# An eigenstate layer and a feed forward on eight cores: the MLP of all groups first, then groups 0 and 1 as a pair

## The chip, the cores and the metric

The kernel runs on the 8 cores of one Trainium2 chip, with the same program on each and other rows of the data. The metric is the device time of the slowest core, in microseconds (us), as the median of 3 runs.

## What is computed

The reference, cut to what matters. `x` has 4 sequences of 2048 tokens with 256 features; all of it is float32.

```python
def _reference_tuple_inner(x, ...):            # on the layernorm of x
    xn = _layernorm(x, n1_g, n1_b)
    beta = jnp.einsum('btd,kd->btk', xn, in_proj_w)
    br, bi = (beta[..., :K], beta[..., K:])
    cr, ci = _eigenstate_fft(log_decay, frequency, br, bi)   # a causal scan with a complex decay
    ...                                                      # coupling inside the heads
    out = jnp.einsum('btk,dk->btd', eig, out_proj_w)
    h = jax.nn.sigmoid(jnp.einsum('btd,ed->bte', xn, gate_w) + gate_b) * out
    x = x + h
    x2 = _layernorm(x, n2_g, n2_b)
    hid = jax.nn.silu(jnp.einsum('btd,md->btm', x2, mlp_w1) + mlp_b1)      # 256 -> 1024
    x = x + jnp.einsum('btm,dm->btd', hid, mlp_w2) + mlp_b2                # 1024 -> 256

x = x + _layernorm(_L0_attn_ref(_layernorm(x), ...))
x = x + _layernorm(_L0_ffn_ref(_layernorm(x), ...))   # y = silu(h @ w1 + b1); x + 0.5 * (y @ w2 + b2),
                                                      # w1, w2 dequantised from int32 with a scale for each 128 rows
```

## The kernel before

Each core has 1024 tokens of its own, in 4 **groups** of 256 (two tiles of 128 rows each), and the 1024 tokens before them (the **past**), of which it needs only the state that the scan starts from. Five engines run a list of steps each, written out by hand as the tables TENSOR, SCALAR, VECTOR and POOL; a step `name:n` calls the function `name` with group, chunk or slot `n`, and every engine works through its list in order, waiting on semaphores.

The **head** of the program builds tables of sines and powers (`angles`, `half_angle_sine`, `cosine`, `spiral`, `turn_by_chunk`), reduces the past to a state (`past_sums`, `past_stats`, `scale_spiral`, `past_sum`, `past_dots`, `state`), and takes each group through this chain: `x_variance` and `norm_x` (`norm_first` for group 0), `turn_x` (transposes), `move_x`, `beta` and `gate_product` on TensorE, `rotate_in`, `scan`, `turn_back` and `join_turned` on VectorE (a rotation, the recurrence, the rotation back), `out` on TensorE, `first_residual`, `x1_variance`, `x1_factor` (GpSimd), `x1_mean`, `norm_x1` (ScalarE) and `turn_x1` (transposes).

After that each group is one **phase** of the MLP and later one of the feed forward, set by PHASES. A phase has 4 **slots** q of 256 hidden units: `up:q` on TensorE, `activate:q` on ScalarE (silu, then a rounded copy `hid_hi`), `low_hidden:q` on GpSimd (the rest, `hid_lo`) and `down:q` on TensorE. Every product of the weights is made of three fp32r matmuls, high times high, high times low and low times high (function `three`, lines 539 to 541). The hidden units have a ring of 3 buffers (RING), `up` has two halves of a PSUM tile (`ps_hid`), and `down` accumulates into one of two halves of `ps_acc`. Between MLP and feed forward of a group stand `second_residual`, `half_result`, `y_mean`, `norm_y`, `turn_y`, `plain_y`, `high_y` and `low_y`; behind the feed forward `result`, `z_mean`, `scale_z` and `finish`.

The feed forward's weights come as int32 into the buffers of the MLP's weights, `wup_raw` and `wdown_raw`, as soon as `low_wup` and `low_wdown` have read these; `dequantise` (VectorE), `high_ffn` (ScalarE) and `low_ffn` (GpSimd) turn them into high and low parts.

TensorE's clock is granted by a throttle. The table IDLE and the step `warm_in_gate` put **idle products** in front of steps: bf16 matmuls of 128x256 on a zero tile, whose results are written over. There are 129 of them: 31 and 38 ahead of `turn_x:0`, 4 ahead of `gate_product:0`, 14 ahead of `turn_x:1`, 41 ahead of `turn_x1:0` and 1 ahead of `turn_x:2`.

Of the kernel before, what the change touches and what calls it, by code (L numbers as in the profile page):

```python
# [5 lines left out]
F32 = mybir.dt.float32  # L6
# [3 lines left out]
ALU = mybir.AluOpType  # L10
# [17 lines left out]
def build(nc, D, K2, M, TOKENS):  # L28
# [41 lines left out]
    with ExitStack() as ctx:  # L70
# [7 lines left out]
        wout = sb("wout_sb", [P, D])  # L78
# [166 lines left out]
        gate_rest_made, first_normed = sem("gate_rest_made"), sem("first_normed")  # L245
        scanned_made, back_made = sem("scanned_made"), sem("back_made")
# [26 lines left out]
        PHASES = [("mlp", 0), ("mlp", 1), ("mlp", 2), ("ffn", 0), ("mlp", 3), ("ffn", 1), ("ffn", 2), ("ffn", 3)]  # L273
        Q = SLOTS * len(PHASES)
        phase_of = {what: p for p, what in enumerate(PHASES)}

        def in_order(text):
# [3 lines left out]

        TENSOR = in_order("""
            warm_in_gate:31 turn_x:0 turn_spiral:0 beta_bias:0 turn_spiral:1 gate_product:0 beta:0 past_sum:0
            turn_spiral:2 past_sum:1 turn_spiral:3 spiral_total:0 past_sum:2 past_sum:3 state_of_offset:0
            state:0 couple:0 turn_x:1 out:0 beta:1 turn_x1:0 gate_product:1 turn_x:2 up:0 beta:2 up:1 out:1
            turn_x:3 up:2 down:0 up:3 gate_product:2 turn_x1:1 beta:3 down:1 out:2 down:2 up:4 down:3 up:5 up:6
            up:7 down:4 gate_product:3 turn_x1:2 down:5 down:6 down:7 up:8 up:9 out:3 up:10 turn_y:0 up:11
            down:8 down:9 up:12 down:10 up:13 turn_x1:3 down:11 up:14 down:12 down:13 up:15 turn_y:1 up:16
            down:14 up:17 up:18 down:15 down:16 up:19 turn_y:2 down:17 up:20 down:18 up:21 down:19 up:22 up:23
            down:20 down:21 down:22 up:24 up:25 turn_y:3 down:23 up:26 down:24 up:27 up:28 down:25 down:26  # L290
            down:27 up:29 up:30 down:28 up:31""")
# [12 lines left out]
        VECTOR = in_order("""
            split_frequency:0 angles:0 angles:1 powers:0 cosine:0 spiral:0 x_variance:0 norm_first:0
# [1124 lines left out]
```

## Time and profile before

| | us |
|---|---|
| median of 3 runs (151.53 to 151.74) | 151.62 |
| the profiled execution, its own time | 151.5 |
| its span, on its slowest core (core 6) | 149.7 |
| spans of the 8 cores | 148.4 to 149.7 |
| busy: TensorE, VectorE, ScalarE, GpSimd | 139.6, 106.1, 97.3, 98.6 |

The span reaches from the first to the last instruction of a core; 1.8 us of the execution's time lie around it. Busy time is a sum over the span. A TensorE row's duration is that of a pipelined matmul, so that neighbours overlap; what one costs is the distance from its start to the next start. "f32" matmuls that are not fp32r (gate, beta, out, past sum) are recorded as two passes for each instruction.

### The profile page before, as it was taken

What the parts mean: (1) busy time and instruction counts of PE and PEld (TensorE: products, weight loads), DVE (VectorE), ACT (ScalarE), POOL (GpSimd) and SP (SyncE); (2) the same over time, 40 slices, a digit from 0 to 9 for tenths busy, and PEclk for the clock granted to TensorE, in tenths of its full rate; (3) what the DMA queues carried; (4) which work ended last, traced back from release to release, by engine and by line L of the source; (5) the groups of instructions that cost most, each with busy time, mean ns of one, the idle gap of its engine ahead of it and who ended that gap; (6) DMA issues with size and microseconds to landing.
All of it is one profiled execution on the core that took longest, in us unless ns stands there. A gap on an engine that the chain in (4) does not pass through costs nothing.

```text
span 149.7 us, 3045 instructions; the slowest of 8 cores (148.4 to 149.7 us)
## 1 busy us (share of the span) xinstructions
PE 139.6 (93%) x1077; PEld 131.0 (87%) x1077; DVE 106.1 (71%) x349; ACT 97.3 (65%) x206; POOL 98.6 (66%) x101
## 2 busy tenths in 40 slices
PE   7976998899999899999999999999999999999950
PEld 5866787688789699998999999999999999999950
DVE  3988975867999999999956507758757402948563
ACT  4195386643768593697599877696865369946820
POOL 5302968195048859998999998495756536955181
PEclk9999599999999999999999999999999999999997
DMA  3999970296000690000000000000000000200032
GB/s 13 326 290 315 314 267 10 70 245 250 2 0 0 201 346 20 2 0 4 0 0 0 4 0 0 0 4 0 2 2 4 0 0 0 73 1 0 0 114 96
DMA packets 3856, 11.15 MB, mean 74 GB/s; under 512 B 641, under 2 KB 1410, under 8 KB 3074
## 3 DMA queue, kind: packets, MB, share of 16 engines
q1 hardware_dynamic: 3698, 10.83, 23.1%
q8 instruction: 8, 0.13, 0.4%
q10 hardware_dynamic: 144, 0.13, 0.3%
q14 instruction: 6, 0.05, 0.1%
HBM read 9.91 MB, written 1.05 MB: 73 GB/s over the span
## 4 chain that ended last, share of the span: by engine, by line
PE 71%; DVE 21%; issue 2%; DMA 1%; POOL 1%; ACT 1%; DVEq 0%
PE ps_acc L539 9%; PE ps_acc L540 9%; PE ps_acc L541 9%; PE ps_hid L540 9%; PE ps_hid L539 9%; PE ps_hid L541 9%; PE ps_gate L606 3%; PE ps_T L571 3%; PE ps_hid L660 2%; PE ps_out L623 2%; DVE wup_raw L1289 2%; DVE scanned L1173 2%; PE ps_beta L593 1%; DVE turned_in L1156 1%; DMA cols_sb<-cols 1%
## 5 line engine op out<-in xcount | busy, mean ns | idle before, releaser
L512 POOL TENSOR_TENSOR hid_lo<-past,hid_hi 128x512 fp32r<-128x512 f32 x30 | 41.0, 1370 | 22.0 <-ACT hid_hi L770 21.5
L939 ACT ACTIVATE past<-ps_hid,cols_sb 128x256 f32<-128x256 f32 x62 | 25.8, 468 | 18.2 <-PE ps_hid L541 13.0
L770 ACT ACTIVATE hid_hi<-past 128x512 fp32r<-128x512 f32 x31 | 19.6, 633 | 1.0
L539 PE MATMUL ps_hid<-x1T_hi,wup_hi 128*128 128x256 f32 x64 | 18.7, 292 | 0.0
L539 PE MATMUL ps_acc<-wdown_hi,hid_hi 128*128 128x256 f32 x64 | 18.6, 291 | 0.0
L540 PE MATMUL ps_hid<-x1T_lo,wup_hi 128*128 128x256 f32 x64 | 18.1, 282 | 0.0
L541 PE MATMUL ps_hid<-x1T_hi,wup_lo 128*128 128x256 f32 x64 | 18.0, 282 | 0.0
L540 PE MATMUL ps_acc<-wdown_lo,hid_hi 128*128 128x256 f32 x64 | 18.0, 281 | 0.0
L541 PE MATMUL ps_acc<-wdown_hi,hid_lo 128*128 128x256 f32 x64 | 17.9, 280 | 0.0
L540 PE MATMUL ps_hid<-yT_lo,fup_hi 128*128 128x256 f32 x62 | 17.5, 283 | 0.0
L539 PE MATMUL ps_hid<-yT_hi,fup_hi 128*128 128x256 f32 x62 | 17.5, 282 | 0.0
L541 PE MATMUL ps_hid<-yT_hi,fup_lo 128*128 128x256 f32 x62 | 17.4, 281 | 0.0
L539 PE MATMUL ps_acc<-fdown_hi,hid_hi 128*128 128x256 f32 x54 | 15.3, 282 | 0.0
L540 PE MATMUL ps_acc<-fdown_lo,hid_hi 128*128 128x256 f32 x54 | 15.2, 281 | 0.0
L541 PE MATMUL ps_acc<-fdown_hi,hid_lo 128*128 128x256 f32 x54 | 15.1, 280 | 0.0
L539 PEld LDWEIGHTS ps_hid<-x1T_hi,wup_hi 128*128 128x128 f32 x64 | 12.1, 189 | 0.2 <-issue 0.2
L539 PEld LDWEIGHTS ps_acc<-wdown_hi,hid_hi 128*128 128x128 f32 x64 | 12.1, 189 | 0.1
L540 PEld LDWEIGHTS ps_acc<-wdown_lo,hid_hi 128*128 128x128 f32 x64 | 12.1, 189 | 0.1
L540 PEld LDWEIGHTS ps_hid<-x1T_lo,wup_hi 128*128 128x128 f32 x64 | 12.1, 188 | 0.1
L541 PEld LDWEIGHTS ps_acc<-wdown_hi,hid_lo 128*128 128x128 f32 x64 | 12.1, 189 | 0.0
L541 PEld LDWEIGHTS ps_hid<-x1T_hi,wup_lo 128*128 128x128 f32 x64 | 12.0, 188 | 0.0
L541 PEld LDWEIGHTS ps_hid<-yT_hi,fup_lo 128*128 128x128 f32 x62 | 11.7, 189 | 0.0
(229 smaller groups left out, 395.3 us busy)
## 6 DMA issues: line engine op xcount, KB each, us to landing
scales<-s SPq DMA_DIRECT2D x2, 1024.0 KB, 10.2
x_in<-x_own SPq DMA_DIRECT2D x4, 256.0 KB, 6.4
past<-x_past SPq DMA_DIRECT2D x2, 512.0 KB, 6.4
wup_raw<-w SPq DMA_DIRECT2D x1, 1024.0 KB, 9.3
wdown_raw<-w SPq DMA_DIRECT2D x1, 1024.0 KB, 12.2
wup_raw<-q SPq DMA_DIRECT2D x1, 1024.0 KB, 8.5
wdown_raw<-q SPq DMA_DIRECT2D x1, 1024.0 KB, 7.7
out<-rows_g SPq DMA_DIRECT2D x3, 256.0 KB, 2.5
```

The lines of the kernel that those rows point to most:

```text
L512: nc.gpsimd.tensor_tensor(low, plain, high.bitcast(F32), ALU.subtract).then_inc(low_done, 1)
L539: nc.tensor.matmul(dst, w_hi, a_hi, start=start, stop=False, **kw)
L540: nc.tensor.matmul(dst, w_hi, a_lo, start=False, stop=False, **kw)
L541: return nc.tensor.matmul(dst, w_lo, a_hi, start=False, stop=stop, **kw)
L571: last = nc.tensor.transpose(ps_T[:, k, t * P:(t + 1) * P], src[:, t, k * P:(k + 1) * P], ident)
L606: last = nc.tensor.matmul(ps_gate[:, t, :], xT[:, b, c, t * P:(t + 1) * P], wgate_raw[:, c, :], start=(c == 0 and t == 0), stop=False, ski ...
L623: last = nc.tensor.matmul(ps_out[:, t, :], back[:, b, 0, t * P:(t + 1) * P], wout[:, :], start=(t == 0), stop=True, skip_group_check=True)
L660: last = nc.tensor.matmul(ps_past, spiral[c][:, t * P:(t + 1) * P], past[:, c * CT + t, :], start=(c == 0 and t == 0), stop=(c == NCH - 1 ...
L770: return nc.scalar.activation(dst, src, ACT.Identity, scale=scale, bias=bias)
L939: last = nc.scalar.activation(plain[:, h, :], hidden(q, h), ACT.Silu, bias=bias[:, m:m + 1])
L1173: nc.vector.tensor_tensor_scan(scanned[:, b, :], a_val.to_broadcast([P, W]), turned_in[:, g, :], start, ALU.mult, ALU.add).then_inc(scanne ...
L1289: nc.vector.scalar_tensor_tensor(out=flat, in0=flat.bitcast(I32), scalar=-128.0, in1=scales[:, part], op0=ALU.add, op1=ALU.mult).then_inc( ...
```

## The change

PHASES is put in another order, all four MLP phases ahead of the feed forward. The feed forward's phases 4 and 5 (groups 0 and 1) become a pair: a slot of the pair has 128 hidden units for both groups, so that `up` makes 6 matmuls of 128x512 where it made 12 of 128x256, `activate` makes one silu of 128x512, and `down` adds into `ps_gate` and `ps_out`. For groups 2 and 3 `turn_y` writes to `x1T`, since `yT` holds both groups of the pair. All four tables are written anew. Of group 0 the part behind `out` is taken tile by tile (`first_tile`, `first_factor`, `first_shift`, `first_norm`, `first_turn`), and its `join_turned` is dropped: `out:0` makes two products for a tile, with `wout` and with `wout_back`, which is `wout` with its halves exchanged and the sign turned. The loads at the start become a table too, in the order that they had. The idle products number 82: 66 in one row ahead of `turn_x:0`, then 4, 2 and 1 around `gate_product:0` and `turn_spiral:0`, 2 ahead of `beta:1` and 7 ahead of `out:1`.

```diff
+            return {4: ps_gate, 5: ps_out}[p][:, :, :] if p in PAIR else ps_acc[:, p % 2, :, :]
...
-        PHASES = [("mlp", 0), ("mlp", 1), ("mlp", 2), ("ffn", 0), ("mlp", 3), ("ffn", 1), ("ffn", 2), ("ffn", 3)]
+        PHASES = [("mlp", 0), ("mlp", 1), ("mlp", 2), ("mlp", 3), ("ffn", 0), ("ffn", 1), ("ffn", 2), ("ffn", 3)]
+        PAIR = (4, 5)
...
+            return (yT_hi, yT_lo) if g < 2 else (x1T_hi, x1T_lo)
...
+            high_ffn:0 activate:2 plain_x1:1 high_x1:1 activate:3 norm_x1:2 activate:4 activate:5 high_ffn:1
...
-        IDLE = {("turn_x1", 0): 41, ("turn_x", 0): 38, ("gate_product", 0): 4, ("turn_x", 1): 14, ("turn_x",
-                2): 1}
+        IDLE = {("turn_x", 0): 66, ("gate_product", 0): 2, ("out", 1): 7, ("beta", 1): 2, ("turn_spiral", 0):
+                1}
...
+            def first_factor(t):
+
+                st = st_1[0]
+                pool.wait_ge(first_var, t + 1)
+                nc.gpsimd.tensor_tensor(st.r[:, t:t + 1], st.var[:, 0, t:t + 1], minus_half[:, 0:1],
+                                        ALU.pow).then_inc(first_factored, 1)
...
+                parts = [(0, wout), (1, wout_back)][:2 if g == 0 else 1]
                 for t in range(ST):
+                    for k, weight in parts:
+                        last = nc.tensor.matmul(ps_out[:, t, :], back[:, b, k, t * P:(t + 1) * P], weight[:, :],
+                                                start=(t == 0 and k == 0), stop=(k == len(parts) - 1),
+                                                skip_group_check=True)
...
+                if in_pair(q):
+                    m = q - SLOTS * PAIR[0]
+                    for c in range(KT):
+                        last = three(ps_hid[:, q % 2, :, :], w_hi[:, c, m * P:(m + 1) * P],
+                                     w_lo[:, c, m * P:(m + 1) * P], a_hi[:, :, c, :], a_lo[:, :, c, :],
+                                     start=(c == 0), stop=(c == KT - 1))
...
+                if s == 0 and p in PAIR:
+                    pe.wait_ge(gate_done, NG)
+                    pe.wait_ge(gated, NG)
+                elif s == 0 and p >= 2:
+                    pe.wait_ge(emptied, p - 1 if p < PAIR[0] else p - 3)
...
+                for to, of in HALVES:
+                    scaled(wout_back[of, :], ps_coupled[to, :], -0.5)
                 scaled(wout[:, :], ps_coupled, 0.5).then_inc(wout_made, 1)
...
+            def first_tile(t):
...
+                link(nc.vector.scalar_tensor_tensor(out=ps_out[:, t, :], in0=gate[:, 0, t, :], scalar=1.0,
+                                                    in1=ps_out[:, t, :], op0=ALU.add, op1=ALU.mult))
+                last = nc.vector.scalar_tensor_tensor(
+                    out=rows_g[:, 0, t, :], in0=rows_g[:, 0, t, :], scalar=st_x[0].ratio[:, to],
+                    in1=ps_out[:, t, :], op0=ALU.mult, op1=ALU.add)
...
+                link(nc.vector.bn_stats(st.raw[:, t, :], rows_g[:, 0, t, :]))
+                link(nc.vector.bn_aggr(st.mv[:, t, :], st.raw[:, t, :]))
+                nc.vector.tensor_scalar(st.var[:, 0, to], st.mv[:, t, 1:2], EPS, None, ALU.add).then_inc(first_var, 1)
```

TensorE between `out:0` and `up:0`, before (`out` writes `ps_out`, `beta` writes `ps_beta`, `gate_product` writes `ps_gate`, a transpose reads `const_sb`, `up` writes `ps_hid`):

```order
L623 MATMUL ps_out<-wout_sb,back 128x256 x2
L593 MATMUL ps_beta<-xT,win_raw 128x256 x2
L552 MATMUL ps_T<-idle_rows 128x256 x41
L571 MATMUL ps_T<-const_sb,x2n 128x128 x4
L606 MATMUL ps_gate<-wgate_raw,xT 128x256 x4
L610 MATMUL ps_gate<-gate_three,ones_three 128x256 x2
L552 MATMUL ps_T<-idle_rows 128x256
L571 MATMUL ps_T<-const_sb,rows_g 128x128 x4
L539 MATMUL ps_hid<-x1T_hi,wup_hi 128x256
```

The same stretch now, from the transposes `turn_x:2` that follow `out:0` to the first matmul of `up:0`:

```order
L600 MATMUL ps_T<-const_sb,rows_g 128x128 x4
L637 MATMUL ps_beta<-xT,win_raw 128x256 x2
L650 MATMUL ps_gate<-wgate_raw,xT 128x256 x4
L654 MATMUL ps_gate<-gate_three,ones_three 128x256 x2
L579 MATMUL ps_out<-idle_rows 128x256 x7
L669 MATMUL ps_out<-wout_sb,back 128x256 x2
L616 MATMUL ps_T<-const_sb,x2n 128x128 x4
L650 MATMUL ps_gate<-wgate_raw,xT 128x256 x4
L654 MATMUL ps_gate<-gate_three,ones_three 128x256 x2
L600 MATMUL ps_T<-const_sb,rows_g 128x128 x4
L566 MATMUL ps_hid<-x1T_hi,wup_hi 128x256
```

`beta:2`, `out:1`, `gate_product:2` and `turn_x:3` now stand ahead of `up:0`; before, they stood behind it. `gate_product:1` and `turn_x:2` stood ahead of `up:0` already.

VectorE between `turn_back:0` and the shift of group 0's second norm, now (`ps_beta` is read by `rotate_in`, `back` is written by `turn_back`, `s_shift` by `first_shift`):

```order
L1276 TENSOR_TENSOR back<-scanned,sin_t 128x256
L1243 TENSOR_TENSOR turned_in<-ps_beta,cos_t 128x256
...
L1265 SCALAR_TENSOR_TENSOR scanned<-tiny,turned_in 128x256
L1310 SCALAR_TENSOR_TENSOR ps_out<-gate,ps_out 128x256
...
L1322 TENSOR_SCALAR s_var<-s_mv 128x1
L1274 TENSOR_TENSOR back<-scanned,cos_t 128x256
L1279 TENSOR_TENSOR back<-scanned,sin_t 64x256 x2
L1327 TENSOR_SCALAR s_shift<-s_mv,s_factor 128x1
```

`rotate_in:1` and `scan:1` now stand between `turn_back:0` and the first residual, and `turn_back:1` between the two tiles' variances and `first_shift:0`; before, `first_residual:0`, `x1_variance:0` and `x1_mean:0` followed `join_turned:0` directly.

TensorE in the pair, one step `up` of phase 4, now:

```order
L566 MATMUL ps_hid<-yT_hi,fup_hi 128x512
L567 MATMUL ps_hid<-yT_lo,fup_hi 128x512
L568 MATMUL ps_hid<-yT_hi,fup_lo 128x512
L566 MATMUL ps_hid<-yT_hi,fup_hi 128x512
L567 MATMUL ps_hid<-yT_lo,fup_hi 128x512
L568 MATMUL ps_hid<-yT_hi,fup_lo 128x512
```

Each of the 8 slots of the pair has these 6 rows in place of 12 rows of 128x256; the 12 rows of its `down` are as many as before.

## Rows read from the trace of the kernel before

**Rows 1.** The cores: span and mean granted clock.
```profile
core 0: 148.4 us, clock 0.993
...
core 6: 149.7 us, clock 0.983
```

**Rows 2.** Busy time in a stretch (start:end, length, PE, PEld, DVE, ACT, POOL, clock, DMA share, GB/s).
```profile
57.12:143.00 85.88, 85.88 (x714) 85.07 (x713) 55.30 (x173) 62.82 (x127) 64.78 (x54) 1.00 0.01 4
```

**Rows 3.** The timeline of TensorE (start us, length us, engine, line, tiles, count).
```profile
6.12 4.31 PE L552 MATMUL ps_T<-idle_rows 128*128 128x256 bf16 x38
...
12.46 0.66 PE L571 MATMUL ps_T<-const_sb,rows_g 128*128 128x128 f32 x4 [2.03 <-DVE rows_g L1132]
...
31.88 4.64 PE L552 MATMUL ps_T<-idle_rows 128*128 128x256 bf16 x41
...
36.46 0.66 PE L571 MATMUL ps_T<-const_sb,x2n 128*128 128x128 f32 x4
...
39.80 0.36 PE L539 MATMUL ps_hid<-x1T_hi,wup_hi 128*128 128x256 f32 x1
...
52.08 0.63 PE L571 MATMUL ps_T<-const_sb,x2n 128*128 128x128 f32 x4 [0.48 <-ACT x2n L770]
...
57.12 0.28 PE L539 MATMUL ps_hid<-x1T_hi,wup_hi 128*128 128x256 f32 x1
```

**Rows 4.** The same timeline, two matmuls of up, 34 starts apart.
```profile
60.10 0.28 PE L540 MATMUL ps_hid<-x1T_lo,wup_hi 128*128 128x256 f32 x1
...
64.18 0.29 PE L541 MATMUL ps_hid<-x1T_hi,wup_lo 128*128 128x256 f32 x1
```

**Rows 5.** Busy time in a stretch of the head.
```profile
15.00:16.00 1.00, 1.00 (x5) 0.84 (x4) 0.96 (x7) 0.35 (x2) 1.00 (x2) 0.50 1.03 350
```

**Rows 6.** The timeline of ScalarE and VectorE in the head.
```profile
6.97 0.42 ACT L784 ACTIVATE cos_t<-spiral_tab 128x260 f32<-128x260 f32 x1 [4.22 <-DVE spiral_tab L1039]
...
8.14 0.30 DVE L1056 TENSOR_SCALAR cos_t<-cos_t 128x260 f32<-128x260 f32 x1
...
10.03 0.51 ACT L887 ACTIVATE yT_hi<-past,sp_mv 128x256 fp32r<-128x256 f32 x1
```

**Rows 7.** Busy time of VectorE alone in two stretches.
```profile
12.41:26.35 13.94, 11.20 (x63) 0.88 0.67 219
...
35.93:39.07 3.14, 2.96 (x10) 1.00 0.14 57
```

**Rows 8.** The chain of waits (start us, us, what).
```profile
25.92 0.42 DVE x2n L1117
...
29.42 0.43 DVE back L1190
...
31.21 0.71 DVE ps_out L1201
...
65.88 1.73 PE ps_gate L606 x8
67.61 0.32 PE ps_gate L610 x2
...
86.97 0.44 PE ps_T L571 x4
...
144.53 0.43 DVE rows_g L1313
...
145.82 0.27 DVE rows_g L1323
```

**Rows 9.** The timeline of the DMA queue, and the page's DMA issues.
```profile
26.81 0.33 SPq L388 DMA_DIRECT2D wup_raw<-q  x1
...
scales<-s SPq DMA_DIRECT2D x2, 1024.0 KB, 10.2
```

**Rows 10.** The timeline of VectorE, one operation at two places.
```profile
28.53 0.85 DVE L1184 TENSOR_TENSOR back<-scanned,sin_t 64x256 f32<-64x256 f32 x2
...
51.94 1.83 DVE L1184 TENSOR_TENSOR back<-scanned,sin_t 64x256 f32<-64x256 f32 x2
```

More of the change, by code:

```diff
@@ L285, in build @@
[L285 to L289, printed above, removed]
@@ L331, in build @@
-        IDLE = {("turn_x1", 0): 41, ("turn_x", 0): 38, ("gate_product", 0): 4, ("turn_x", 1): 14, ("turn_x",
-                2): 1}
+            turn_x:0 warm_in_gate:4 beta_bias:0 gate_product:0 turn_spiral:0 beta:0 turn_spiral:1 past_sum:0
+            turn_spiral:2 turn_spiral:3 past_sum:1 spiral_total:0 past_sum:2 past_sum:3 couple:0 turn_x:1
+            state_of_offset:0 state:0 beta:1 out:0 turn_x:2 beta:2 gate_product:1 out:1 turn_x1:0 gate_product:2
+            turn_x:3 up:0 up:1 up:2 down:0 beta:3 turn_x1:1 up:3 out:2 down:1 down:2 up:4 up:5 down:3
@@ new lines, in build @@
+        VECTOR = in_order("""
+            split_frequency:0 angles:0 x_variance:0 angles:1 norm_first:0 powers:0 cosine:0 past_stats:0
+            spiral:0 past_stats:1 x_variance:1 past_variance:0 turn_by_chunk:0 offsets:0 past_variance:1
+            turn_by_chunk:1 rotate_in:0 x_variance:2 x_mean:1 x_variance:3 offset_share:0 past_dots:0 x_ratio:0
+            x_mean:2 scan:0 turn_back:0 rotate_in:1 scan:1 first_tile:0 first_tile:1 turn_back:1 first_shift:0
+            join_turned:1 first_shift:1 x_ratio:1 x_mean:3 rotate_in:2 first_residual:1 low_x1:0 x1_variance:1
+            scan:2 x1_mean:1 x_ratio:2 turn_back:2 join_turned:2 dequantise:0 dequantise:1 first_residual:2
+            low_x1:1 x1_variance:2 rotate_in:3 x1_mean:2 x_ratio:3 scan:3 second_residual:0 turn_back:3
+            half_result:0 join_turned:3 low_x1:2 first_residual:3 x1_variance:3 dequantise:2 y_mean:0 x1_mean:3
+            second_residual:1 low_x1:3 dequantise:3 half_result:1 y_mean:1 low_y:0 second_residual:2 low_y:1
+            half_result:2 rest_of_z:0 y_mean:2 second_residual:3 rest_of_z:1 half_result:3 y_mean:3 rest_of_z:2
+            low_y:2 result:0 rest_of_z:3 low_y:3 result:1 z_mean:0 result:2 z_mean:1 low_hidden:30 z_mean:2
+            low_last:0 last_result:0 last_result:1 last_centre:0 last_centre:1 last_finish:0 last_finish:1""")
@@ L387, in _ @@
+            for name, n in LOADS:
+                todo[name](n)
             sp.wait_ge(wup_lod, 4)
@@ L655, in past_sum @@
             def past_sum(c):
+                if c in (1, 2):
+                    keep_busy("past_sum", c, ps_hid[:, 0, 1, :], start=False)
+                elif c == 3:
+                    keep_busy("past_sum", c, ps_out[:, 0, :])
                 pe.wait_ge(spiral_done, c + 1)
@@ L679, in state @@
             def state(_):
+                keep_busy("state", 0, ps_out[:, 0, :])
                 pe.wait_ge(dots_made, 1)
@@ L934, in activate @@
                 plain, high, _ = hidden_parts(q)
-                for h in range(2):
+                if in_pair(q):
+                    m = q - SLOTS * PAIR[0]
+                    last = nc.scalar.activation(plain.rearrange("p m n -> p (m n)"),
+                                                ps_hid[:, q % 2, :, :].rearrange("p m n -> p (m n)"), ACT.Silu,
+                                                bias=bias[:, m:m + 1])
+                for h in range(0 if in_pair(q) else 2):
                     m = 2 * (q % SLOTS) + h
```

216 lines of the change are left out of this document (131 added, 85 removed).

## The prediction

> **What bounds the kernel now.** I read the cores first. The time is that of core 6, whose span is 1.3 us longer than core 0's at a clock of 0.983 against 0.993 [rows 1]. Its profiled execution took 151.5 us, 0.1 under the median of 151.62; all sums below start from 151.5 and its span of 149.7.
>
> Next, busy time by stretches. From 57.12 to 143.0 TensorE is busy for all of 85.88 us at full clock, while VectorE has 55, ScalarE 63 and GpSimd 65 [rows 2]. So behind about 57 us only two things shorten the program: fewer or cheaper matmuls, or an earlier start of this full stretch with less work left in it. The reader is to see in the timeline of TensorE how it begins: group 0's transposes at 36.46 follow 41 idle products that filled a wait, `up:0` starts at 39.80, and there is one more wait of 0.48 at 52.08 before `up:4` at 57.12 [rows 3]. Ahead of 36.46 the chain of waits runs mostly through VectorE: the dot products with the past end at 26.34, the rotation back ends at 29.85, and the first residual starts at 31.21 [rows 8].
>
> So the question is when `up:0` comes, what TensorE has behind it by then, and whether it stays full.
>
> **The head, up to group 0.** The 66 idle products of one row cost no more than the 31 and 38 before: 38 took 4.31 us, 0.11 each [rows 3], so that the row ends about 0.3 us before the old one's 10.43, near 10. `norm_first` is then done, because `x_variance:0` moved ahead of `angles:1`; `turn_x:0` follows near 10 instead of 12.46. Little of that counts, since the next wait is elsewhere: ScalarE now does `past_sums` ahead of the sines. In the old order these sums ended at 10.03, and from the first sine to `cosine` on VectorE took 8.14 - 6.97 = 1.17 us [rows 6]. The sines now begin at 10.03, and `cosine` on VectorE at 11.2.
>
> From there VectorE works through. Old VectorE had 11.20 us of work in the 13.94 from 12.41 to the end of the dot products at 26.35 [rows 7]. The same work is due now, with `cosine` and `spiral`, which I put at 1.3 us from their old place between 8.14 and `x_variance`, and 0.5 us of gaps between linked instructions. 11.2 + 11.2 + 1.3 + 0.5 = 24.2; I take 24.5, so 1.8 earlier.
>
> From the dot products to `back` went 29.85 - 26.34 = 3.5 us; without the subtraction of 0.43 that `join_turned:0` was, it takes 3.1 [rows 8]: 27.6. `out:0` took 31.21 - 29.85 = 1.36 up to the residual, and it has four more passes at 1.73 / 8 = 0.216 [rows 8], so 2.2: 29.8. That addition is hidden, because VectorE first does `rotate_in:1` and `scan:1`, 3.14 us [rows 7], up to 30.7. The two extra copies of `wout_back` on ScalarE end before 27.6 by my count.
>
> Each `first_tile` is a residual of two instructions with statistics; the last tile of the program shows all but one of them, 145.82 - 144.53 = 1.29, and the other is like its 0.43 [rows 8], so 1.75 and 3.5 for both: 34.2. `turn_back:1` (0.85 and 0.43 [rows 8, 10]) goes ahead of `first_shift:0`: 35.5; then `join_turned:1` and `first_shift:1`: 36.1. Two norms on ScalarE with `gate_tanh:1` between end near 37.4, against 36.46 in the old trace [rows 3]. From there to `up:0` took 39.80 - 36.46 = 3.34 [rows 3]. Now `norm_x:3` stands in the way on ScalarE, and the first half of the low part suffices; I set both against each other. **`up:0` comes at 40.8, 1.0 later.** The bounds of this sum are 40.0 and 42.5.
>
> **What TensorE has behind it by then.** Work that stood behind the old `up:0` and is now done ahead of it, in the time in which idle products ran: `beta:2` and `out:1`, four passes of 0.216 each, 0.86 and 0.86; `turn_x:3`, 0.44; `gate_product:2`, 1.73 + 0.32 = 2.05 [rows 8]. That is 4.21 us. The wait of 0.48 at 52.08 [rows 3] goes too, since group 1's `back` is ready near 36 and its norm long before `up:3` ends. The full stretch thus has 4.7 us less and begins 1.0 later: -3.7. At `up:4` I expect 53.4 in place of 57.12.
>
> The first load of the feed forward's weights waits for the last `low_wup`. GpSimd now does it behind `first_factor:0`, so that the issue moves from 26.81 [rows 9] to about 34.3; the scales behind it need 10.2 us to land [rows 9], about 45. `dequantise:0` is due at 46.4 on VectorE, behind `join_turned:2`. The cover is 1.4 us; if it went, `first_residual:2`, `low_x1:1` and `up:4` behind it would be late.
>
> **The pair.** 34 starts of `up` span 64.18 - 60.10 = 4.08, 0.120 each [rows 4]. Two of them are now one of twice the columns. The trace has no fp32r matmul of 512 columns. At most it costs twice 0.120, and nothing is gained; the nearest row is a pass of the gate product, 0.216 [rows 8], which also has a fresh 128x128 f32 weight and takes nearly twice a 256-column stream. I take this: 48 x (0.240 - 0.216) = **-1.15 us**. `down` keeps its 256 columns.
>
> The other end would be that a 512-column matmul takes what one of 256 columns takes, so that all 48 dropped ones are won: 48 x 0.120 = 5.8 us. The rows speak against it: a pass of the gate product takes 1.8 times as long as a step of `up`, so that time goes with the stream and not with the count.
>
> The Trainium skill, "TensorE: Matmul & The Clock Gate", section "Back-to-back issue gap", stands near that other end: it gives a stream of weight loads and matmuls of 512 columns a sustained 131 ns each. By it the pair would gain 48 x (0.240 - 0.131) = 5.2 us and the sum be 143.5. No 512-column row is here to try it; the 120 ns of a 256-column step [rows 4] leave little room for it.
>
> **New waits.** In the four MLP phases in a row the engines are fuller than before. I followed each step to `up:16` and find covers of 0.2 to 1.4 us at `down:0`, `up:6`, `up:12` and `down:12`. The tightest is ScalarE's `norm_x1:2`, which stands ahead of `activate:4` and waits for VectorE; `gate_product:3` fills TensorE meanwhile. VectorE's own times are not firm: two half-width products of `turn_back` took 0.85 us in the head and 1.83 later, beside GpSimd's `low_hidden` [rows 10]. For that I add **1.0 us**, with 0 and 3 as bounds. `plain` steps, `low_ffn` and `result` go beside full matmul work; the tail from the last matmul is unchanged.
>
> Sum: 151.5 - 3.7 - 1.15 + 1.0 = **147.6 us**.
>
> **The rivals.**
> *TensorE waits more.* The covers above fail in two or three places, for 2 to 3 us instead of 1. For it: VectorE's solid work from 11 to 56 us. Against it: old VectorE was as full from 40 to 70 and TensorE waited little. 148.6 to 150.4.
>
> *The clock falls in the head.* 47 idle products fewer, and TensorE has waits of up to 1.3 us between the steps of `past_sum`. In the old trace it sat idle for 2.03 us ahead of 12.46 [rows 3] and the clock was 0.50, the 1.2 GHz level, at 15 [rows 5]; core 0 had less of that and was 1.3 us shorter [rows 1]. Where the fall meets `out:1`, the transposes and `gate_product:2`, it delays `up:0` by about as much: 148.7 to 149.5. The Trainium skill says in the same page, section "The HAM clock gate", that the slow clock is the default and activity releases it; by that rule any thinning of the idle products is paid for, and the trace agrees for the old gap.
>
> *Slower: VectorE becomes the bound of the MLP phases.* Place: `norm_x1:2` ahead of `activate:4` and `norm_y:1` ahead of `activate:13`, both on ScalarE and both waiting for VectorE; while they wait, no silu empties `ps_hid`, and `up` stops after two slots. Price: each rotation back and each rotation in may take 1.0 us more [rows 10]; with three groups and two such operations in each, up to 6 us, of which about 1.3 are covered. It decides from a lateness of 3.9 us beyond my 1.0, in all. Then 152 to 153.5. Against it: GpSimd is idle between its slots.
>
> *The pair gains nothing*, because a 512-column matmul costs two of 256: 148.7. *The pair gains all*, because a 512-column matmul costs one of 256: 151.5 - 3.7 - 5.8 + 1.0 = 143.0.
>
> **How the numbers follow.** Forecast, with its own range of 146.2 to 148.6: 0.57. More waits: 0.16. The clock: 0.10. Slower: 0.13. The pair gains nothing: 0.02. The pair gains all: 0.02. A change under 0.2% (0.3 us), about what can be told from none here, falls to the far end of the waits and the near end of the slower rival: 0.04. That leaves 0.83 for faster and 0.13 for slower. The range of 145.8 to 150.4 takes in the head's bounds, the pair's, the waits and the clock, and leaves out the slower rival and the pair that gains all.
>
> **What would show it.** `turn_x:0` near 10 and `cosine` near 11.2; the dot products ending near 24.5; `up:0` near 40.8 with `beta:2`, `out:1`, `gate_product:2` and `turn_x:3` ahead of it; `up:4` near 53.4; 512-column matmuls 0.216 apart; waits of TensorE behind `up:0` of 1 us in sum. Wrong I would be with a first `up` past 44, with waits over 4 us between `up:0` and `up:16`, or with a clock of 0.5 behind 35 us.

## The result, and the profile after

The changed kernel takes 150.19 us (median of four executions, 149.13 to 150.27), the kernel before 151.63: a ratio of 0.9889, with a 95% interval of 0.9844 to 0.9933. It is faster by 1.44 us where 4.0 were forecast. 150.19 lies inside the range, near its upper end; the forecast's own time, 147.6, was reached by no execution. Here and below a ratio leaves out executions that are over 1.5% above the fastest of the same kernel or in which half of the chip's cores ran at a lower clock; a median is over all.

The cores of the profiled execution (150.27 us), against [rows 1]:

```profile
core 0: 145.9 us, clock 0.996
...
core 2: 146.7 us, clock 0.999
...
core 6: 148.5 us, clock 0.988
core 7: 148.3 us, clock 0.978
```

The reader is to see two groups. Five cores (0, 1, 3, 4, 5) stand at 145.6 to 146.0, which is what the forecast meant: 147.6 less the 1.8 us around the span is 145.8. Cores 6 and 7 are 2.5 us longer, and the latest core is the time. In two other executions the latest were cores 5 and 1, and core 2, so that no core is slow by itself.

TensorE on core 6, against [rows 3]; the last two lines are the first matmul of `up:0` and the last matmul of the program:

```profile
10.17 0.60 PE L600 MATMUL ps_T<-const_sb,rows_g 128*128 128x128 f32 x4
...
18.49 1.05 PE L698 MATMUL ps_hid<-scanned,scales 128*128 128x128 f32 x4 [1.98 <-DVE scanned L1163]
19.34 1.91 PE L710 MATMUL ps_hid<-past,spiral_tab 128*128 128x256 f32 x4
...
43.24 0.36 PE L566 MATMUL ps_hid<-x1T_hi,wup_hi 128*128 128x256 f32 x1
...
142.95 0.28 PE L568 MATMUL ps_gate<-fdown_hi,x1T_lo 128*128 128x256 f32 x1
```

and on core 0, with `gate_product:0` (L650) ahead:

```profile
12.40 1.97 PE L650 MATMUL ps_gate<-wgate_raw,xT 128*128 128x256 f32 x8
...
17.22 0.68 PE L698 MATMUL ps_hid<-scanned,scales 128*128 128x128 f32 x4 [1.23 <-DVE scanned L1163]
17.74 1.09 PE L710 MATMUL ps_hid<-past,spiral_tab 128*128 128x256 f32 x4
...
40.39 0.36 PE L566 MATMUL ps_hid<-x1T_hi,wup_hi 128*128 128x256 f32 x1
...
140.10 0.28 PE L568 MATMUL ps_gate<-fdown_hi,x1T_lo 128*128 128x256 f32 x1
```

`turn_x:0` is near 10 as forecast, and `up:0` on core 0 comes at 40.39 (forecast 40.8). On core 6 it comes 2.85 us later. There TensorE waits 1.98 us for VectorE's `scanned` ahead of `turn_spiral:1`, and what follows takes one and a half to nearly two times as long: 1.05 for 0.68, 1.91 for 1.09. The windows of core 6 (columns as in [rows 2]) name the reason, against [rows 5]; the last of them answers to [rows 2]:

```profile
19.00:20.00 1.00, 1.00 (x5) 0.91 (x5) 1.00 (x9) 0.97 (x4) 0.60 (x1) 0.50 1.04 305
20.00:21.00 1.00, 1.00 (x3) 0.78 (x3) 0.97 (x3) 1.00 (x3) 1.00 (x2) 0.50 0.87 313
21.00:22.00 1.00, 1.00 (x6) 0.95 (x5) 0.93 (x4) 0.41 (x1) 0.62 (x2) 0.50 0.92 328
...
43.24:143.50 100.26, 99.83 (x770) 95.97 (x770) 63.74 (x204) 71.50 (x140) 73.51 (x62) 1.00 0.11 36
```

The clock is at 0.50, the 1.2 GHz level, from 19 to 22 us. Behind `up:0` all is well, at full clock. Of the 100.26 - 99.83 = 0.43 us without work in the last line, 0.27 stand behind the last matmul, which ends at 142.95 + 0.28 = 143.23; so TensorE waits for 0.16 us in the whole full stretch, and on every other core for 0.18. From the start of `up:0` to the end of the last matmul it is 100.0 us on all eight cores. In the kernel before it was 104.6 on all eight, with 0.5 of waits; on core 6 from 39.80 [rows 3] to the end of

```profile
144.15 0.28 PE L541 MATMUL ps_gate<-fdown_hi,x1T_lo 128*128 128x256 f32 x1
```

So the loss lies ahead of `up:0`, on core 6 ahead of 24 us.

What made `scanned` late, from the timelines of ScalarE, VectorE and GpSimd on core 6 (answering to [rows 6]):

```profile
8.91 0.42 ACT L954 ACTIVATE x1T_hi<-past 128x256 fp32r<-128x256 f32 x1 [6.15 <-DMA past<-x_past]
...
11.91 0.30 DVE L1139 TENSOR_SCALAR cos_t<-cos_t 128x260 f32<-128x260 f32 x1 [1.40 <-ACT cos_t L854]
...
13.21 1.52 DVE L1149 SCALAR_TENSOR_TENSOR scales<-scales,sin_t 64x256 f32<-64x256 f32 x1
...
13.18 1.27 POOL L497 TENSOR_TENSOR win_rows_sb<-win_rows_sb,gain_rows_sb 128x512 f32<-128x512 f32 x1 [4.62 <-DMA gain_rows_sb<-gain_rows]
```

and the same two instructions on core 0:

```profile
12.68 0.42 DVE L1149 SCALAR_TENSOR_TENSOR scales<-scales,sin_t 64x256 f32<-64x256 f32 x1
...
13.50 1.27 POOL L497 TENSOR_TENSOR win_rows_sb<-win_rows_sb,gain_rows_sb 128x512 f32<-128x512 f32 x1 [4.91 <-DMA gain_rows_sb<-gain_rows]
```

`past_sums` (L954), now ahead of the sines, starts when the first half of the past lands: 8.37 to 8.91 us on seven cores and 10.75 on core 7. The cosine follows 3.0 us behind on every core. On core 6 this brings the sine half of `spiral` (L1149) to 13.21, where GpSimd has begun `weight_rows` (L497) 0.03 us before, and it takes 1.52 in place of 0.42. On core 0 it is over when `weight_rows` begins. Core 7, the other late one, has another cause. Its past lands at 10.75, ScalarE's `move_x:0` comes late behind it, and TensorE starts `gate_product:0` at 14.77 where core 0 has 12.40:

```profile
14.77 3.09 PE L650 MATMUL ps_gate<-wgate_raw,xT 128*128 128x256 f32 x8 [0.86 <-ACT xT L836]
...
19.92 0.68 PE L698 MATMUL ps_hid<-scanned,scales 128*128 128x128 f32 x4
```

The clock is at 0.50 from 16 to 18 us, and `gate_product:0` takes 3.09 for 1.97. The cosine half of `spiral` runs into `weight_rows` there (1.09 us for 0.40), but TensorE waits for nothing ahead of `turn_spiral:1`, at 19.92: its own work is late already.

In the profile's chain of core 6 the past's landing is now a link ("DMA past<-x_past 4%"); before, no load stood in the chain with more than 1%.

Three causes could be meant by this, and the experiments are there to tell them apart: the landing of the past (A), the clock that the fewer idle products no longer hold (B), or the collision of `spiral` with `weight_rows`, which is not yet in the first expectations.

### The profile page after: what moved, and what is told of

It reads as the page before. It is cut to its first block, busy times and chain, and to the rows that moved or that the text cites. A ratio compares the mean times of both kernels' runs of the same rounds, so it can differ in the third digit from the quotient of the medians.

```text
span 148.5 us, 2865 instructions; the slowest of 8 cores (145.6 to 148.5 us)
## 1 busy us (share of the span) xinstructions
PE 136.2 (92%) x986; PEld 124.8 (84%) x986; DVE 101.7 (69%) x349; ACT 96.3 (65%) x201; POOL 98.6 (66%) x102
## 3 DMA queue, kind: packets, MB, share of 16 engines
HBM read 9.91 MB, written 1.05 MB: 74 GB/s over the span
## 4 chain that ended last, share of the span: by engine, by line
PE 70%; DVE 16%; DMA 4%; ACT 3%; issue 2%; SPq 1%; POOL 1%; DVEq 0%
PE ps_hid L566 10%; PE ps_hid L568 9%; PE ps_hid L567 9%; PE ps_acc L566 7%; PE ps_acc L567 7%; PE ps_acc L568 7%; DMA past<-x_past 4%; PE ps_hid L710 3%; PE ps_T L600 2%; PE ps_gate L568 2%; PE ps_gate L566 2%; PE ps_gate L567 2%; PE ps_out L566 1%; PE ps_out L568 1%; PE ps_out L567 1%
## 5 line engine op out<-in xcount | busy, mean ns | idle before, releaser
L539 POOL TENSOR_TENSOR hid_lo<-past,hid_hi 128x512 fp32r<-128x512 f32 x30 | 40.5, 1357 | 19.5 <-ACT hid_hi L836 19.3
L1022 ACT ACTIVATE past<-ps_hid,cols_sb 128x256 f32<-128x256 f32 x46 | 19.1, 466 | 11.7 <-PE ps_hid L568 11.6
L566 PEld LDWEIGHTS ps_hid<-x1T_hi,wup_hi 128*128 128x128 f32 x64 | 12.1, 188 | 0.7 <-issue 0.3
L566 PEld LDWEIGHTS ps_acc<-wdown_hi,hid_hi 128*128 128x128 f32 x64 | 12.1, 188 | 0.6 <-issue 0.4
L567 PEld LDWEIGHTS ps_acc<-wdown_lo,hid_hi 128*128 128x128 f32 x64 | 12.1, 188 | 0.1
L568 PEld LDWEIGHTS ps_hid<-x1T_hi,wup_lo 128*128 128x128 f32 x64 | 12.1, 189 | 0.0
L568 PEld LDWEIGHTS ps_acc<-wdown_hi,hid_lo 128*128 128x128 f32 x64 | 12.1, 189 | 0.0
L1015 ACT ACTIVATE past<-ps_hid,cols_sb 128x512 f32<-128x512 f32 x8 | 5.5, 688 | 8.6 <-PE ps_out L568 3.8
L579 PE MATMUL ps_T<-idle_rows 128*128 128x256 bf16 x66 | 9.3, 313 | 1.0 <-DVE idle_rows L1048 1.0
L836 ACT ACTIVATE x2n<-rows_g,s_shift,s_factor 128x256 f32<-128x256 f32 x8 | 4.4, 591 | 8.0 <-DVE s_shift L1327 4.9
L579 PEld LDWEIGHTS ps_T<-idle_rows 128*128 128x128 bf16 x66 | 7.3, 112 | 2.8 <-DVE idle_rows L1048 1.0
L836 ACT ACTIVATE past<-ps_T,cols_sb 128x256 f32<-128x256 f32 x16 | 8.1, 555 | 2.0 <-PE ps_T L600 1.3
L1348 DVE TENSOR_TENSOR ps_acc<-ps_acc,rows_g 128x512 f32<-128x512 f32 x4 | 2.8, 690 | 8.7 <-POOL rows_g L530 5.3
L566 PE MATMUL ps_hid<-x1T_hi,fup_hi 128*128 128x256 f32 x30 | 8.6, 286 | 0.0
```

The source lines that it names most:

```text
L539: nc.gpsimd.tensor_tensor(low, plain, high.bitcast(F32), ALU.subtract).then_inc(low_done, 1)
L566: nc.tensor.matmul(dst, w_hi, a_hi, start=start, stop=False, **kw)
L567: nc.tensor.matmul(dst, w_hi, a_lo, start=False, stop=False, **kw)
L568: return nc.tensor.matmul(dst, w_lo, a_hi, start=False, stop=stop, **kw)
L579: nc.tensor.matmul(dst, idle_rows[:, 0:P], idle_rows[:, :], start=start, stop=True, skip_group_check=not start)
L836: return nc.scalar.activation(dst, src, ACT.Identity, scale=scale, bias=bias)
```

## The experiments

Each ratio is to the kernel before, run on the same chip in the same group, with its 95% interval.

**ScalarE's order put back** (`e1_sines_first`):

```
-decay_tanh:0 past_sums:0 half_angle_sine:0 sine:0 square_sine:0 move_x:0
+decay_tanh:0 half_angle_sine:0 sine:0 square_sine:0 past_sums:0 move_x:0
```

> The changed kernel with one step moved back: on ScalarE the three sine steps stand ahead of past_sums again, as in the kernel before. Theory A (the past's landing is at the root of the head: past_sums ahead of the sines makes the cosine wait for the first half of the past, which lands between 8.4 and 10.8 us on the eight cores): the cosine comes at 10.5 to 10.7 on every core, whenever the past lands, set by powers on VectorE; x_variance:1 is then bounded by the landing of x1 near 14.3; the first up comes at 40 to 41 on all cores, their spans draw together at 145.5 to 146.3, and the time is 147.8 (147.3 to 148.4). Theory B (the thinner idle products let the clock fall to 0.5, and this alone makes the late cores late): some core still shows a clock of 0.5 for 3 to 4 us between 15 and 22, and the time is 149.5 to 150.3.

149.49 us, ratio 0.9818 (0.9779 to 0.9858). The cosine came at 10.2 to 11.0 on seven cores and at 12.1 on one, and the spans drew together, but for one core at 148.4. There another load stood in the chain (ScalarE, then TensorE, core 6):

```profile
20.73 1.06 ACT L836 ACTIVATE wup_hi<-wup_raw 128x1024 fp32r<-128x1024 f32 x1 [1.69 <-DMA wup_raw<-w]
...
22.36 3.68 PE L710 MATMUL ps_hid<-past,spiral_tab 128*128 128x256 f32 x8 [1.13 <-ACT spiral_tab L836]
```

`high_wup:0` waits for `w1` ahead of `scale_spiral:2`, and the last two `past_sum` ran at a clock of 0.50 (3.68 us; 1.97 on core 0). About half of what A expected (1.1 us by the ratios, of 2.4), and the intervals of this kernel and of the changed one still meet; three of its six executions were at 150.0 to 150.2.

**More idle products, alone and with that order** (`e2_idle_spiral`, `e3_both`): `("turn_spiral", 1): 12` added to `IDLE`.

> The changed kernel with 12 more idle products (12 x 0.108 = 1.3 us) ahead of turn_spiral:1, in the wait in which core 6 sat idle for 1.98 us and after which its clock was 0.50. Theory A: the fall goes where the wait is as long as on core 6 (there 1.6 us of half-clock matmuls are won back), but the cosine stays behind the past's landing, and a core whose past lands late has no wait there and gains nothing or loses up to 1.3 us: 149.3 to 150.6. Theory B: no core's clock falls behind 15 us, and the time is 147.5 to 148.5.

> Both edits, the sines first and 12 more idle products ahead of turn_spiral:1. Theory A: within 0.4 us of the run with the sines first alone, 147.5 to 148.5. Theory B: within 0.4 us of the run with the idle products alone. If both causes count, it is the fastest of the three, 147.3 to 147.8.

Alone 150.31 us, 0.9874 (0.9836 to 0.9912), no better than the changed kernel's 0.9889. No core's clock fell behind 18 us any more. But core 1, whose past landed at 10.16, fell at 14 to 17, as core 7 above, and was the last with 148.8; and the idle products have their price where TensorE has nothing to wait for (six cores at 146.5 to 147.3, one of them with a collision). Both edits: 149.1, 0.9819 (0.9777 to 0.9861), like the order alone. So more idle products are no remedy: they hold the clock, but filling the wait does not bring the work that was waited for. That the fall has its share in the loss is not refuted by this run.

**The landing made later** (`e5_past1_first`): `past:1 past:0` in place of `past:0 past:1` in `LOADS`.

> The changed kernel with the loads of the two halves of the past exchanged, nothing else: past_sums reads the half that now lands second. A half is 512 KB and the core moves some 300 to 380 GB/s there, so that it lands about 1.5 us later. Theory A: the cosine comes 1.5 us later on every core (near 12.9 where it was 11.4), the dot products with the past and the first up follow by nearly as much, and the time is 151.0 to 152.3. Theory B: the landing is covered, and the time stays within 0.5 us of the changed kernel's 150.2.

151.81 us, 0.9968 (0.9940 to 0.9996). `past_sums` began at 10.2 to 11.3 on all cores, `up:0` came at 42.8 to 44.8. It fits A in size; but on all eight cores an instruction of `cosine` or of `spiral` now ran into `weight_rows` as well (0.80 to 1.36 us each), and on five of them the clock fell at 14 to 18 us, as on core 7 above. So this run doesn't part landing, collision and clock.

**`w1` out of the chain as well** (`e7_wup_later`, from the sines first; again as `c_e7`):

```
-scale_spiral:1 high_wup:0 scale_spiral:2 scale_spiral:3 high_wup:1
+scale_spiral:1 scale_spiral:2 scale_spiral:3 high_wup:0 high_wup:1
```

> The sines first, and on ScalarE high_wup:0 behind scale_spiral:3 instead of ahead of scale_spiral:2. In the run with the sines first the one late core (6) had high_wup:0 wait 1.69 us for the landing of w1; behind it scale_spiral:2 and past_sum:2 were late, and the clock was 0.50 from 23 to 25 us. Theory A (loads at the root of the head, now that of w1): no core waits for w1 ahead of past_sum:2, none shows a clock of 0.5 behind 15 us, all spans lie at 145.5 to 147.0, and the time is 148.0 to 148.9 in every execution, where with the sines first it spread from 148.8 to 150.2. Theory B (the clock falls because the idle products are too few, whatever waits): some core of some execution still has a fall, and the time still spreads from 148.8 to 150.2.

> The sines first and high_wup:0 behind scale_spiral:3 once more, beside the changed kernel. Theory A: 147.5 to 148.7, and 1.2 to 2.2 us under the changed kernel. By the prediction's sum with the pair at 0.3 us instead of 1.15: 147.6 + 0.85 = 148.45.

148.39 us, 0.9778 (0.9741 to 0.9815), and 148.27, 0.9762 (0.9722 to 0.9802), here 1.3 us by the ratios under the changed kernel on the same chip. No core of the executions that the ratios count was over 147.1. The profiled executions, 152.15 and 152.44 us, are not counted; in each of them one core was at 150.3 and 150.6. There VectorE's `x_variance:0`, which the change put ahead of `angles:1`, got its rows of `x` only at 8.81 and 10.17 (6.36 on core 6 of the changed kernel), and cosine, collision and a clock of 0.50 from 15 to 20 us followed. So an order without the past's landing still hangs on that of `x`. The expected 148.45 was the prediction's sum with the pair at its measured worth; that it nearly came is luck, since the 1.0 us of waits in that sum never came (below). The expectation that no core would fall behind 15 us was wrong: three cores had 0.50 at 28 to 30 us, and `up:0` 0.9 us later than the rest.

**The same move alone** (`e11_wup_only`), beside the changed kernel (`c_after`):

> The changed kernel with only high_wup:0 moved behind scale_spiral:3; past_sums still ahead of the sines. Theory A, with the past's landing as the main root: w1 had been late by 0.52 us on one core of the changed kernel only, so that the gain is 0 to 0.5 us, and the cosine still follows the past's landing by 3.0 us. If w1's landing is the main root: most of the gain of both moves, 1.2 us or more.

> The changed kernel itself once more, beside the three others of this group. Theory A (landings at the root of the head make one or more of the eight cores late): 149.1 to 150.8, above the run with both of ScalarE's steps moved by 1.2 to 2.2 us, and the latest core of an execution is 1.5 to 3 us longer than its shortest. If the difference between the earlier groups was one of chips: within 0.4 us of that run.

150.41 us, 0.9902 (0.9869 to 0.9934): nothing, as A expected (0 to 0.5 us). The changed kernel on that chip: 149.69, 0.9849 (0.9796 to 0.9901), with two of its five counted executions at 150.3 and 151.0 and three at 148.8 to 149.1. That spread is what led to the next run. In the changed kernel's two profiles and in this one, the sine half took 1.40 to 1.55 us on seven cores of 24. Four of them lost their clock behind it and were at 148.4 to 149.0 us; three kept it, at 146.7 to 146.9. Of the other 17 only one was over 147, core 7 above. So, against the 145.6 to 146.0 us of undisturbed cores, the collision alone costs a core about 1 us, and the fall of the clock behind it some 2 us more.

**The collision alone taken away** (`e12_rows_behind_spiral`): `past_sums` stays ahead of the sines; GpSimd's `weight_rows` waits for `spiral`.

```
                 pool.wait_ge(win_rows_in, 16)
+                pool.wait_ge(spiral_made, 1)
```

> The changed kernel, past_sums still ahead of the sines, with one wait added on GpSimd: weight_rows starts only when VectorE's spiral is made. In the changed kernel, on the cores where the past lands after about 8.7 us, the spiral's sine half takes 1.4 to 1.6 us instead of 0.42 beside weight_rows; TensorE then waits 1.8 to 2.0 us, and on some of them the clock falls to 0.50. If the collision is most of what the late past costs: the sine half takes 0.42 on every core, no core waits over 1.4 us ahead of turn_spiral:1, no fall at 18 to 23 us, and the time is 148.6 to 149.4. If the landing itself is: the cosine still 3.0 us behind it, and the time within 0.4 us of the changed kernel's 149.7 to 150.2.

148.19 us, 0.9779 (0.9756 to 0.9802). On core 1 the past landed at 8.91, exactly as late as on core 6 of the changed kernel (ScalarE, VectorE, GpSimd, TensorE):

```profile
8.91 0.42 ACT L955 ACTIVATE x1T_hi<-past 128x256 fp32r<-128x256 f32 x1 [6.03 <-DMA past<-x_past]
...
13.22 0.42 DVE L1150 SCALAR_TENSOR_TENSOR scales<-scales,sin_t 64x256 f32<-64x256 f32 x1
...
13.82 1.27 POOL L498 TENSOR_TENSOR win_rows_sb<-win_rows_sb,gain_rows_sb 128x512 f32<-128x512 f32 x1 [5.20 <-DVE scales L1150]
...
17.40 0.68 PE L699 MATMUL ps_hid<-scanned,scales 128*128 128x128 f32 x4 [0.73 <-DVE scanned L1164]
...
core 1: 145.8 us, clock 0.992
```

The sine half takes 0.42, TensorE waits 0.73 instead of 1.98, the clock stays, and the core's span is 145.8 instead of 148.5. The spans of all eight were 145.3 to 146.3. This is better than I expected of it, and it turned theory A round: a landing near 9 us costs little as such (9.29 on core 3 of this run, with 146.2), and the collision that it leads to, with the fall of the clock behind it, costs nearly all.

**Side by side on one chip** (`c_after2`, the changed kernel; `e12b`, with that wait; `e14_best`, with that wait, `high_wup:0` later and 18 idle products):

> The changed kernel beside the two others of this group. If the collision of the spiral's sine half with weight_rows makes the late cores: about half of the executions at 150.1 to 151.0, with a core of 148.3 to 149.3, and the others at 148.8 to 149.2; the profiled one shows the sine half at 1.4 to 1.6 us on each core that is late behind 18 us.

> The changed kernel with weight_rows behind the spiral once more, on the same chip as the changed kernel. If the collision is the cause: 148.0 to 148.9 in every execution, at least 1.0 us under the changed kernel's median, and no core over 147.2. If the earlier difference was one of chips or of luck: within 0.4 us of the changed kernel.

> weight_rows behind the spiral, high_wup:0 behind scale_spiral:3, and the idle products ahead of out:0 and beta:2, with past_sums still ahead of the sines. If w1's landing and the later fall of the clock cost what the runs with the sines first showed: 147.4 to 148.0, and no core over 146.4. If weight_rows was all: within 0.2 us of the run with that wait alone.

150.32 us (149.96 to 150.81), 0.9882 (0.9845 to 0.9919), against 148.69 (148.25 to 150.18), 0.9785 (0.9735 to 0.9834): 1.63 us for one wait by the medians, 1.5 by the ratios, and the intervals do not meet. In the profiled execution of the changed kernel the two latest cores, both 148.4, were the two with a sine half of 1.40. One execution with the wait still had a core at 148.4, which I had not expected; in the profiled one the last core (5) was one whose past landed at 9.85, with `gate_product:0` at a clock of 0.50 from 15 us. `e14_best`: 148.99, 0.9782 (0.9731 to 0.9834), nothing more where 147.4 to 148.0 were expected. Its profiled execution (152.1 us, not in the ratio) shows the landing alone, on core 3, whose span was 150.2 (ScalarE, VectorE, TensorE):

```profile
11.76 0.42 ACT L955 ACTIVATE x1T_hi<-past 128x256 fp32r<-128x256 f32 x1 [9.19 <-DMA past<-x_past]
...
16.05 0.42 DVE L1150 SCALAR_TENSOR_TENSOR scales<-scales,sin_t 64x256 f32<-64x256 f32 x1
```

No half of `spiral` collides, but `gate_product:0` starts at 15.77 and takes 3.75 us, and the clock is at 0.50 from 15 to 21. So a very late landing still costs, without any collision, but seldom.

**What is left in the head.** From `e7_wup_later`: VectorE's `x_variance:1` behind `turn_by_chunk:1` (`e9_x1_later`), and idle products (`e8_fill`: `("out", 0): 8, ("beta", 2): 10`).

> The kernel of the run before, and on VectorE x_variance:1 behind turn_by_chunk:1 instead of ahead of past_variance:0. With the sines first every core had VectorE wait 0.4 to 1.6 us there for x1. Theory A: that wait no longer stands ahead of the spiral's turn, scanned is made 1.5 to 2.5 us earlier, and TensorE is the next to bound (its beta:0 ends near 16): the dot products and up:0 come 0.5 to 1.2 us earlier, spans 144.8 to 146.2, time 147.2 to 148.2. Theory B: no change beyond 0.2 us against the run before.

> Both moves, and idle products in two waits of TensorE: 8 ahead of out:0 (in a wait of 0.97 us) and 10 ahead of beta:2 (in one of 1.29 us). With both moves alone three cores of a profiled execution still had a clock of 0.50 at 28 to 30 us, and up:0 0.9 us later than the rest. If the clock is what is left: no fall behind 24 us, spans of 145.2 to 145.9 on nearly all cores, 147.3 to 148.0 in all, 0.3 to 0.8 under the run with both moves. If the idle products delay what they stand ahead of: no gain, or up to 0.3 us slower.

`e9_x1_later` missed: 148.52, 0.9783 (0.9743 to 0.9824). The wait for `x1`, 1.26 us on core 0, only changed its name, since the next step waited 1.48 us for ScalarE's `past_squares`:

```profile
14.69 0.17 DVE L1180 TENSOR_SCALAR sp_var<-sp_squares 128x4 f32<-128x4 f32 x1 [1.48 <-ACT yT_hi L963]
```

`turn_spiral:1` came 0.8 us earlier on core 0 (16.31 for 17.11), but the work moved behind it kept VectorE busy, and the dot products started at 23.60 for 23.25.

`e8_fill`: 148.08 us, 0.9775 (0.9727 to 0.9823). No fall, spans of 145.1 to 146.1 in the profiled execution; the fastest median of the study, but its interval covers those of the other versions near 0.978, and none of these is told apart from another.

**The pair undone** (`e4_split_pair`, from `e7_wup_later`): each `up` of the pair as two halves of 256 columns.

```
-                    for c in range(KT):
-                        last = three(ps_hid[:, q % 2, :, :], ..., a_hi[:, :, c, :], a_lo[:, :, c, :],
+                    for h in range(2):
+                        for c in range(KT):
+                            last = three(ps_hid[:, q % 2, h, :], ..., a_hi[:, h, c, :], a_lo[:, h, c, :],
```

> The kernel with the sines first and high_wup:0 later, with each matmul of 512 columns in the pair's up written as the two of 256 that it stands for (96 matmuls in place of 48), all else the same. By the pitch of the 512-column matmuls in the changed kernel's trace, 0.234 us, against 0.120 for one of 256: 48 x (0.240 - 0.234) = 0.3 us slower than the run two before. By the step of the prediction: 1.15 us slower. By a sustained 131 ns for 512 columns: 5.2 us slower.

148.57 us, 0.9811 (0.9774 to 0.9848), against 148.39: 0.2 by the medians, 0.5 by the ratios (0.0033 x 151.7), and the intervals overlap. By the times alone 5.2 us is out and 1.15 is not. The traces are sharper: from the start of `up:0` to the end of the last matmul it is 100.3 to 100.4 us on all eight cores here and 99.9 to 100.0 in `e7_wup_later`, 0.36 us apart. And two matmuls of the pair in the changed kernel, eleven starts apart (core 6),

```profile
96.70 0.40 PE L566 MATMUL ps_hid<-yT_hi,fup_hi 128*128 128x512 f32 x1
...
99.27 0.39 PE L568 MATMUL ps_hid<-yT_hi,fup_lo 128*128 128x512 f32 x1
```

give (99.27 - 96.70) / 11 = 0.234 us each, against 2 x 0.120 [rows 4], so 0.3 us for the 48. 1.15 us is not there.

**The kernel before without its own fall** (`e10_before_idle`): `("turn_x", 0): 55` in place of 38.

> The kernel before, with 17 more idle products ahead of turn_x:0 (55 in place of 38), which fill the wait of 2.03 us behind which its clock was 0.50 at 15 us on cores 4 and 6. If that fall is what makes these cores longer than the undisturbed 148.4 to 148.7: no core shows 0.5 behind 14 us, all spans lie at 148.3 to 148.9, and the time is 0.8 to 1.3 us under that of the kernel before on the same chip. If the fall costs nothing there: no change.

The spans did what was expected: no clock of 0.50, seven cores at 148.5 to 148.8 and one at 149.2. The time did not: 151.84 us, 1.0013 (0.9989 to 1.0037). In the executions counted, the time is up to 3.3 us above the longest span, where every other kernel here has 1.7 to 1.9. What lies in that rest stays open, and so does what the old fall cost in time. On a core it cost 1.1 us: `up:0` came at 39.72 and 39.80 on the two cores of the kernel before that fell (4 and 6), at 38.47 to 38.83 on its other six, and at 38.47 to 39.11 here.

## Why the prediction was right and wrong, point by point

- **Right: the head's new order and the full stretch.** On a core without a collision `up:0` comes at 40.39 (40.8 forecast), the dot products end at 24.25 (24.5) and `up:4` comes at 53.22 (53.4), all on core 0. The five undisturbed cores have the forecast span. That it fits so well is partly luck (the pair and the new waits, below).
- **Wrong, and the step that failed:** "The same work is due now, with `cosine` and `spiral`, which I put at 1.3 us from their old place". These times hold for the old place, where GpSimd was idle. I moved the work on VectorE to about 11 to 13.5 us and did not ask what GpSimd does there. The change also moves `weight_rows` ahead of `past_factor:0` on GpSimd, from 15.51 in the old trace (core 6) to 12.9 to 14.2; the prediction has no word on it. [Rows 10] held the warning (0.85 us alone, 1.83 beside GpSimd), and I used it for the MLP phases only. Its size on core 6: `turn_spiral:1` starts 1.27 us later than on core 0 (18.49 for 17.22), 1.52 - 0.42 = 1.10 of it by the sine half; and the three steps behind it at half clock, `turn_spiral:1`, `past_sum:0` and `turn_spiral:2`, take 3.41 us from start to start instead of 1.90 (18.49 to 21.90, 17.22 to 19.12), 1.51 more. Together 2.78 of the 2.85 that `up:0` is late.
- **Wrong: one core's landing taken for all.** "The sines now begin at 10.03" came from one core of one execution. They begin 1.85 us behind the landing (8.39 and 10.24 on core 0), which was 7.35 to 10.75 over the 24 cores of the changed kernel's three profiles. A late one leads to the collision where the load of `gain_rows` lands too soon for it (`weight_rows` began at 12.37 to 14.16 in the same profiles), and a very late one, 10.75 on core 7, makes `gate_product:0` late and lets the clock fall by itself. Since the time is that of the latest of eight cores, one is enough.
- **Mis-sized, and luck: the pair and the new waits.** The pair was put at -1.15 us by the pitch of the gate product, 0.216, whose passes have 256 columns and not 512; measured 0.234, which is 48 x (0.240 - 0.234) = 0.3, or 0.36 by the stretches of `e4_split_pair`. The new waits were put at +1.0 us; TensorE waits for 0.16 to 0.18 behind `up:0`. The two errors, 0.8 each, cancel. The rival by "TensorE: Matmul & The Clock Gate" of the Trainium skill, section "Back-to-back issue gap", 131 ns for 512 columns, is refuted for these fp32r matmuls by the 234 ns. (Its sum comes to 143.6 by the prediction's own terms, not 143.5.)
- **The clock rival** named a fall between the steps of `past_sum`, and there it fell. But the missing idle products alone did not let it fall: on the five undisturbed cores, with 47 fewer, it did not fall, and without the collision it stayed on all eight (`e12_rows_behind_spiral`). So a thinning of the idle products is not always paid for. The fall is the second half of another cause, and 0.10 was too little for the two together. That 150.19 lies in the range is luck: its upper end left room for the clock and for more waits, the waits did not come, and the collision has no room of its own in it.
- **The slower rival** (VectorE as the bound of the MLP phases) is refuted by the 0.16 to 0.18 us of waits, and so is the rival that TensorE waits more.

The account: 147.6 + 0.8 (pair) - 0.4 (`up:0`, core 0) - 0.8 (waits) + 0.25 (the work done ahead of `up:0`: of the 104.6 - 100.0 us, 4.0 are left behind the pair's 0.36 and 0.3 of old waits, where 4.2 were forecast) + 0.25 (the tail behind the last matmul, 5.52 for 5.27) = 147.7; core 0 has 145.9 + 1.8 = 147.7. The remaining 2.5 us are the late cores. Of these about 1.5 are gone with the collision; the rest, 0.4 to 1.3 by the medians of the versions near a ratio of 0.978, is the spread of the eight cores, by landings and later falls as far as the profiles show it.

## What to carry to other kernels

When a step is moved on one engine, look at what every other engine does at its new time, and take its duration from a row with the same neighbours (here VectorE beside GpSimd). A step that waits for a load should not stand, in an in-order queue, ahead of steps that wait for nothing: the landing differs by core and by execution, and with eight cores the latest sets the time. If an engine off the critical path shares something with one on it, one cheap wait on the idle engine can be worth as much as a new order (0.9779 here, against 0.9778 for two moves on ScalarE).

## What the runs showed of the hardware

**Some instructions of VectorE and a product on GpSimd exclude each other.** In the three profiles of the changed kernel seven of 24 cores had a half of `spiral` start while `weight_rows` ran. Each of the seven ended 0.28 us after `weight_rows`, whatever was left of it: 13.18 + 1.27 = 14.45 and 13.21 + 1.52 = 14.73 above. With the past's halves exchanged a cosine step that started inside it ended 0.15 to 0.16 us after it on six cores. The other way round GpSimd was held: with VectorE first, `weight_rows` took up to 1.51 us instead of 1.27. So the price is not a share of a bandwidth but the rest of the other's instruction. The Trainium skill, "SBUF — State Buffer", section "SBUF: two separate sides", says so: the two engines share a port pair under an exclusive lock, and whoever starts first keeps it for the whole instruction. The rows agree, for two SBUF inputs on VectorE against a GpSimd product. Not every instruction of VectorE is held: on core 0 of the changed kernel the statistics of `x_variance:1` begin inside `weight_rows` (13.50 to 14.77) and take the 0.75 us that they take elsewhere:

```profile
14.28 0.75 DVE L1062 BATCH_NORM_STATS2 sx_raw<-x_in 128x6 f32<-128x256 f32 x2 [0.39 <-DMA x_in<-x_own]
```

**The same load lands at different times.** The first half of the past landed between 7.35 and 10.75 us in these 24 cases, from the same program; the cosine keeps its 3.0 us to it.
